# Weighing every second step on VectorE while the edge loop drains, and building the last one-hot there

### Which function is being tuned?

```python
def _tconv(x, src, dst, edge_attr, Wq, bq, Wk, bk, Wv, bv, We, Ws, bs):
    q, k, v = (x @ Wq + bq), (x @ Wk + bk), (x @ Wv + bv)      # each reshaped to (n, H, C)
    e = (edge_attr @ We).reshape(-1, H, C)
    kj = k[src] + e
    vj = v[src] + e
    logits = jnp.einsum('ehc,ehc->eh', q[dst], kj) / np.sqrt(C)
    m = segment_max(logits, dst)
    ex = jnp.exp(logits - m[dst])
    denom = segment_sum(ex, dst)
    a = ex / (denom[dst] + 1e-16)
    agg = segment_sum(vj * a[:, :, None], dst)
    return agg.reshape(n, H * C) + x @ Ws + bs
```

### Which lines change?

In chunks 44 and 45, from the fourth lagging step on (n = 847), every odd step is weighed by VectorE: one product of 256 columns with the exponentials broadcast over the channels, and one copy of four columns. It does that three steps ahead of the addition, between the additions of an even and an odd step; then it waits for both results and raises s_wv for TensorE. ScalarE skips these steps. The one-hot of parity 0 for the last steps is made by VectorE in one operation, just ahead of the addition of step 858 (chunk 44, q = 7), in place of the GpSimd and ScalarE operations.

```diff
+        def shared(n):
+            return isinstance(n, int) and n >= NCH * T - LAG + 3 and n % 2 == 1
+
+        def shared_till(n):
+            return sum(shared(k) for k in range(NCH * T - LAG, n + 1))
@@ gpsimd
-                    if j == 14 and lagged(c, 16):
+                    if j == 14 and lagged(c, 16) and main(c):
                         offsets(2 * c - 2, 0)
@@ scalar
-                    if j == 16 and lagged(c, 16):
+                    if j == 16 and lagged(c, 16) and main(c):
                         onehot(c, 0)
...
+                        if shared(n):
+                            continue
@@ tensor
-                        if j % HT == 6:
+                        if j % HT == 6 and main(c):
                             pe.wait_ge(*((s_oh, c - 1) if j < HT else (s_ohs, c)))
-                        pe.wait_ge(s_w, n + 1)
+                        elif j % HT == 6:
+                            pe.wait_ge(s_oh, c - 1 if c == NCH and j < HT else c)
+                        if shared(n):
+                            pe.wait_ge(s_wv, shared_till(n))
+                        elif isinstance(n, int):
+                            pe.wait_ge(s_w, n + 1 - shared_till(n))
+                        else:
+                            pe.wait_ge(s_w, n + 1)
@@ vector
+            def weigh(n):
+                c, j = divmod(n + LAG, T)
+                p = c % 2
+                x, slot, k = (p if j < 16 else 1 - p), (p * T + j + 4) % RV, (j + 4) % T
+                if j >= 16:
+                    dve.wait_ge(s_ex, c)
+                dve.wait_ge(s_ape, n - 3)
+                dve.wait_ge(s_vj, n // 2 + 1)
+                at = w[:, j % 4, :].rearrange("p (h k) -> p h k", h=H)
+                nc.vector.tensor_tensor(at[:, :, 0:C], vj[:, slot, :].rearrange("p (h k) -> p h k", h=H),
+                                        ex[:, x, :, k].unsqueeze(2).to_broadcast([P, H, C]), ALU.mult).then_inc(s_wo, 1)
+                nc.vector.tensor_copy(at[:, :, C], ex[:, x, :, k]).then_inc(s_wo, 1)
+                dve.wait_ge(s_wo, 2 * shared_till(n))
+                dve.sem_inc(s_wv, 1)
...
+                    if not main(c) and q == 7 and lagged(c, 16):
+                        onehot(2 * c - 2, 0)
                     if lagged(c, j):
...
+                    if not main(c) and shared(c * T + j + 3 - LAG) and lagged(c, j + 3):
+                        weigh(c * T + j + 3 - LAG)
                     if lagged(c, j + 1):
                         add(c, j + 1, here[1])
```

More of the change, by code:

```diff
@@ L867, in edges @@
         s_oh, s_w, s_ape, s_acc, s_init = (st.sem(n) for n in ("s_oh", "s_w", "s_ape", "s_acc", "s_init"))
-        s_resc, s_vinit, s_off, s_abs, s_ohs = (st.sem(n) for n in ("s_resc", "s_vinit", "s_off", "s_abs", "s_ohs"))
+        s_resc, s_vinit, s_off, s_abs, s_ohs, s_wv, s_wo = (st.sem(n) for n in ("s_resc", "s_vinit", "s_off", "s_abs", "s_ohs", "s_wv", "s_wo"))
         s_mt, s_m, s_D, s_et, s_ex, s_Y = (st.sem(n) for n in ("s_mt", "s_m", "s_D", "s_et", "s_ex", "s_Y"))
```

### What did one profiled run look like?

The page is one execution under the profiler, slowest core; times in us unless marked ns, Lnnn a source line. Parts: engine busy times, 40 slices in busy tenths (PEclk is TensorE's granted clock), DMA queues, the critical chain, the costliest instruction groups (busy, mean ns, idle before and its releaser), DMA issues. The chain is left out here.

```text
span 4490.2 us, 104456 instructions
## 1 busy us (share of the span) xinstructions
PE 4165.3 (93%) x19602; PEld 3450.2 (77%) x19603; DVE 3740.6 (83%) x8477; ACT 2965.5 (66%) x10420; POOL 2773.1 (62%) x2804
## 2 busy tenths in 40 slices
PE   7989999999999999979899999999999999469993
PEld 4558888888888888846688888888888887359993
DVE  6549999999999999945599999999999999755443
ACT  1217788888888788831178887887888888535331
POOL 1028777777777777600287777777777776244465
PEclk9989999999999999989999999999999999679997
DMA  4548777777777777635677777777777776342343
GB/s 134 159 147 238 220 227 221 216 226 222 217 221 223 214 224 225 188 113 167 184 233 223 222 225 212 226 222 213 220 223 220 224 224 182 132 146 88 106 141 122
DMA packets 577385, 874.84 MB, mean 195 GB/s; under 512 B 110389, under 2 KB 442229, under 8 KB 576598
## 3 DMA queue, kind: packets, MB, share of 16 engines
q0 software_dynamic: 150656, 488.11, 36.5%
q1 hardware_dynamic: 383536, 331.31, 25.1%
q10 hardware_dynamic: 42534, 48.33, 3.4%
HBM read 782.54 MB, written 84.87 MB: 193 GB/s over the span
## 5 line engine op out<-in xcount | busy, mean ns | idle before, releaser
L958 POOL DMA_INDIRECT edge_kv<-kvD,edge_ix x1760 | 1744.4, 991 | 730.3 <-issue 447.6
L1005 ACT ACTIVATE edge_w<-edge_vj,edge_ex 128x64 f32<-128x64 f32 x7040 | 1857.5, 335 | 368.1 <-PE edge_pa L1046 361.8
L1023 PE MATMUL edge_ps<-edge_We,edge_ea 112*128 112x256 f32 x7040 | 1841.9, 384 | 44.0 <-DMA edge_ea<-ea_t_dram 20.9
L1023 PEld LDWEIGHTS edge_ps<-edge_We,edge_ea 112*128 112x128 f32 x7040 | 1329.0, 191 | 282.3 <-DVE edge_prod L1158 47.4
L1046 PE MATMUL edge_pa<-edge_w,edge_oh 128*128 128x260 f32 x3520 | 1094.3, 394 | 55.4 <-DVE acc L1080 30.5
L1027 PE MATMUL edge_ps<-acc,edge_oht 128*128 x3520 | 1058.2, 382 | 0.8 <-ACT edge_oht L973 0.8
L1080 DVE TENSOR_TENSOR acc<-acc,edge_pa 128x260 f32 x1760 | 733.2, 417 | 102.2 <-PE edge_pa L1046 57.6
L1046 PEld LDWEIGHTS edge_pa<-edge_w,edge_oh 128*128 128x128 f32 x3520 | 635.6, 191 | 219.9 <-issue 75.5
L1027 PEld LDWEIGHTS edge_ps<-acc,edge_oht 128*128 128x128 f32 x3520 | 676.2, 192 | 95.5 <-issue 2.3
L1126 DVE TENSOR_TENSOR edge_kj<-edge_kv,edge_ps 128x512 f32<-128x512 f32 x880 | 599.7, 681 | 46.0 <-PE edge_ps L1027 36.5
L1158 DVE TENSOR_TENSOR edge_prod<-edge_kj,edge_ps 128x512 f32<-128x512 f32 x880 | 599.6, 681 | 0.0
(11 more groups left out here) (268 smaller groups left out, 3854.9 us busy)
## 6 DMA issues: line engine op xcount, KB each, us to landing
edge_ea<-ea_t_dram SPq DMA_DIRECT2D x1760, 112.0 KB
edge_kb<-relD SPq DMA_DIRECT2D x178, 160.0 KB
edge_kv<-kvD,edge_ix POOLq DMA_INDIRECT x1760
ffn_xr<-xsD SPq DMA_DIRECT2D x112, 128.0 KB, 2.1
ysD<-ffn_yo SPq DMA_DIRECT2D x112, 128.0 KB, 2.1
kvD<-open_kvs ACTq DMA_DIRECT2D x49, 256.0 KB, 2.3
kvD<-mid_kvs ACTq DMA_DIRECT2D x49, 256.0 KB, 2.5
edge_pen<-penD SPq DMA_DIRECT2D x352, 32.0 KB
```

What stands on the lines that cost most here:

```text
L958: nc.gpsimd.indirect_dma_start(out=kv[:, j % HT, :], out_offset=None, in_=g.kvD, in_offset=bass.IndirectOffsetOnAxis(ap=ix[:, h, j % HT:j ...
L1005: nc.scalar.activation(w[:, j % 4, h * CA:h * CA + C], vj[:, slot, h * C:(h + 1) * C], ACT.Copy, scale=ex[:, x, h, k:k + 1])
L1023: nc.tensor.matmul(ps[:, j % 4, 0:D], ea[:, j % HT, k, :], We[:, k, :], start=(k == 0), stop=(k == 1))
```

### How fast was the old version?

| | |
|---|---|
| time, median of 3 runs (lowest, highest) | 4492.38 us (4492.27, 4501.18) |
| the profiled execution's own time; its span | 4491.94 us; 4490.2 us |
| busy, share of the span: PE, DVE, ACT, POOL | 93%, 83%, 66%, 62% |
| last edge addition of layer 1 and of layer 2, ends at | 1943.77 us, 3849.71 us |
| last kj of layer 2, starts at | 3807.73 us |
| weighing, L1005: count, mean of one of its four products | 7040, 335 ns |
| addition, L1080: count, mean | 1760, 417 ns |

### What happened to the run time?

The edit hardly moved the run time (+0.3%).

The kernel took 4508.40 us (median of 11 runs, 4503.39 to 4512.89) against 4493.53 us for the kernel before (11 runs, 4490.43 to 4501.18). The ratio is 1.003, with a 95% interval of 1.002 to 1.0039: slower by 9 to 18 us, where 4490 us was forecast and 4499 us was the upper end of the range.

A forecast was written before the change was run, and what follows sets the result against it. VectorE was to replace ScalarE as the limit late in each drain: 2.4 us gained in the last twenty steps, 1.2 lost in the first sixteen, net 2.4 for both layers, so 4490 us, 8 times in 10 between 4481 and 4499.

The forecast's parts named there:

- the cost of a pair on VectorE: Late drain: two additions, product and copy take VectorE about 1.8 us, or 1.7 with overlap, against ScalarE's 2.1.
- the way to the slow side: Drains: register loads and VectorE's wait make pairs 2.1 us, losing 7 us per layer; slower by over 0.2%: 0.15.
- those 0.20 us ahead of an addition as issue: Late drain, VectorE's pair: each of two 0.43 us additions has 0.20 us of issue before it.
- The last twenty steps: End of each drain: nine pairs give back 3.6 us, the one-hot costs VectorE about 1.2; gain 2.4 us.
- The first sixteen steps: Start of each drain: eight weighings cost VectorE about 2.5 us, the one-hot costs 1.3 and frees ScalarE 2.6; loss 1.2.
- The one-hot: First sixteen drain steps: one VectorE operation of 1.48 us, costing 1.3 us and taking 2.6 us away from ScalarE.

### Why was the prediction wrong?

A drain is here the time from a layer's last kj (the last first half of a step) to the end of its last edge addition; the two drains together took 84.6 us before and 93.6 us with the change. A pair is an even and an odd step.

**The main cause.** The change made the kernel slower, 4508.4 against 4493.5 us. The part of it that the traces explain, 8.9 us in the two drains, comes from one wait: VectorE waits for its own two results after each of the 34 weighings it took over, and does nothing meanwhile. In a pair of steps the odd addition started 0.52 us after the start of the small copy, with 0.35 us of it shown idle. With that wait taken out of VectorE's stream (TensorE waited for the two results directly) it started 0.07 us after it, a pair took 1.70 instead of 2.16 us, the two drains fell from 93.6 to 79.2 us, and the kernel took 4491.0 against 4495.9 us of the kernel before beside it (ratio 0.9992, interval 0.9983 to 1.0001; with the wait in, 1.003). With the same wait only moved behind the odd addition the drains were 79.7 us, so it is VectorE's standing still that costs, and not the moment at which TensorE is told. The wait thus costs 14.4 us over both drains, and the rest of the change shortens them by 5.4 us.

**The step that failed: the cost of a pair on VectorE.** The prediction added two additions, a product and a copy to 1.7 to 1.8 us and held that against ScalarE's 2.1 us for two steps. The operations were sized rightly: the pair without the wait took 1.70 us. (The product took 0.34 us from start to start where 0.38 was booked, and the copy, a bare estimate of 0.10 to 0.20, took 0.07.) The sum left out the one instruction of the change that is no operation, the wait between the copy and the next addition. It is 0.45 us, more than the product's 0.34 us from start to start. The prediction did name it, with the loading of registers, as the way to the slow side, a pair of 2.1 us and a kernel near 4504 us. That is what came (2.16 us in place of 2.1), but it gave slower by over 0.2% only 0.15. The trace of before showed the price of such a wait in a nearby form: an addition that waits for the one ahead of it was shown 0.21 us idle, starting 0.64 us after it, where an addition between independent operations lets the next start after 0.34 us. The prediction booked those 0.20 us ahead of an addition as issue, and left them out for the copy.

**The last twenty steps.** A gain of 2.4 us was forecast (19.9 to 17.5 us in layer 2). From the start of the addition of step 860 to the end, layer 2 took 19.92 us before, 21.49 us with the change and 17.74 us without the wait, a gain of 2.2. The forecast describes a kernel that does not wait for itself.

**The first sixteen steps.** A loss of 1.2 us was forecast: 2.5 for eight weighings on VectorE, less 1.3 gained by the one-hot. From the last kj to the addition of step 860 it was 22.06 us before, 25.01 us with the change, 21.97 us without the wait, and 20.44 us with the one-hot moved alone. So the one-hot gained 1.6 there, and the weighings cost 1.5 when VectorE did not wait for them, 4.6 when it did. The weighings were sized somewhat too dear, their wait at nothing.

**The one-hot.** It was booked as a small item, about 1.3 us on VectorE against 2.6 us off ScalarE, and moved alone it was worth more: the drains fell by 6.5 us in all, 3.3 per layer, and the kernel took 4489.8 against 4495.9 us (ratio 0.9988, interval 0.9978 to 0.9997). What was missed is that the two halves of the change do not add up. The one-hot gains by relieving ScalarE while ScalarE sets the pace. Once every second weighing has gone to VectorE, VectorE sets the pace, and moving the one-hot there as well added 1.0 us to the drains (92.6 to 93.6) instead of taking 6.5. Nor do the moved weighings add a gain once their wait is out: the drains were 79.2 us with both, 78.1 us with the one-hot alone.

**TensorE's clock is not the cause.** The granted clock in the drain is lower with the change (a mean of 0.71 over the drain of layer 2 against 0.84 before, and 0.52 in 3840 to 3850 us, which is close to the lower of its two levels, 1.2 GHz). But VectorE's pair is as long at the upper level, 2.4 GHz, as at the lower: 3855.79 - 3853.63 = 2.16 us where mostly 0.50 was granted, 3862.24 - 3860.09 = 2.15 us where 1.00 was.

```profile
3860.09 0.42 DVE L1095 TENSOR_TENSOR acc<-acc,edge_pa 128x260 f32 x1 [0.21 <-DVE acc L1095]
...
3862.24 0.43 DVE L1095 TENSOR_TENSOR acc<-acc,edge_pa 128x260 f32 x1 [0.21 <-DVE acc L1095]
```

```profile
core 0: us, PE busy (x) PEld busy (x) DVE busy (x) ACT busy (x) POOL busy (x), PEclk, DMA share, GB/s
3854.00:3857.00 3.00, 2.68 (x7) 1.57 (x6) 1.93 (x7) 1.45 (x7) 0.00 (x0) 0.50 0.01 3
3858.00:3865.00 7.00, 4.48 (x14) 1.93 (x14) 4.44 (x13) 2.03 (x10) 0.00 (x0) 1.00 0.00 0
```

Earlier in the drain, at 0.50, two pairs took 3848.58 - 3844.09 = 4.49 us, so the lower level may have cost a few tenths of a microsecond there.

**What stays open.** The drains explain 8.9 of the 15 us. The rest lies in parts whose code did not change and whose length differs between executions of one kernel, by 4.6 us between two of the change. It may still belong to the change: a second measurement gave 12.65 us in place of 15, again more than the drains. Two unused semaphores were tried as a cause and made no difference clear of noise (ratio 0.9997, interval 0.9988 to 1.0007).

The Trainium skill, "VectorE: DVE Perf Modes", section "Rules for kernel authors", advises for chained operations to "Minimize op *count*, not sems", and its section "The DRAIN you can't avoid" tells of eight copies that took the same time with a semaphore after each as with one after the last. For raising a semaphore this case agrees: without VectorE's wait both operations still raised their counter, and the addition started 0.07 us after the copy. For waiting for it ahead of an independent operation the advice misleads: that cost 0.45 us, 34 times.

### What carries over to other kernels?

When work moves to an engine, write down its waits beside its operations: a wait of an engine for its own result, ahead of work that does not need it, cost 0.45 us here, more than the product it guarded. Elsewhere in this kernel such a wait cost far less (below), so read its price from the trace. If another engine needs both results, let it wait on the counter they raise; if the engine must wait itself, put the wait behind the next independent operation. And measure the parts of a change alone: here the one-hot alone shortened the drains by 6.5 us, the weighing alone lengthened them by 7.9, and together they lengthened them by 8.9, because the one-hot relieved an engine that the weighing had already relieved.

### What did the hardware show unexpectedly?

- A wait on its own last operation held VectorE far longer than the operation: the copy of four columns is recorded with 0.16 us, but the following addition starts 0.52 us after the copy's start with the wait and 0.07 us after it without. That is not the price of every such wait. In the kernel before, a copy that waits for the scan just ahead of it (its line waits for the count that the scan raises) starts 0.03 us after the scan's end:

```profile
3818.67 0.17 DVE L1135 TENSOR_TENSOR_SCAN edge_Y<-edge_wp,edge_TT 128x20 f32<-128x20 f32 x1
3818.87 0.15 DVE L1150 COPY edge_R<-edge_X 128x1 f32<-128x1 f32 x1
```

The trace's records of VectorE's instruction stream, which the busy times leave out, show where the 0.52 us go. With the change the wait is met 0.20 us after the start of the copy, and the addition starts another 0.31 us (0.28 in every other pair) later; in between stand the addition's own waits and its register operation. Without the wait these two kinds of instruction are recorded at 3843.35 and 3843.44 us, while the product that started at 3843.27 us still runs. So the larger part of the price seems to be the preparation of the next operation, which the wait keeps from being done ahead. No run tests that part by itself.
- The first weighing behind the first one-hot took 0.93 us for a product of 256 columns that takes 0.42 us elsewhere. It is the only one in each drain, and a clearing copy of GpSimd ran beside it and beside the one-hot ahead of it, and took 2.23 us. Such a copy took 1.05 us elsewhere, and 1.70 us beside the one-hot in the kernel before:

```profile
3824.10 2.23 POOL L953 COPY acc<-edge_zero 128x1040 f32 x1 [0.55 <-POOL acc L953]
...
3825.67 0.93 DVE L1109 TENSOR_TENSOR edge_w<-edge_vj,edge_ex 128x256 f32<-128x256 f32 x1
```

That the two slow each other down is only read from their overlap and wasn't tested.
